# Full-attention stage: the query and key projection ahead of the scores in each turn

### What does this kernel compute?

```python
def _L1_attn_ref(x, Wq, Wk, Wv, Wo, bo):
    b, s, _ = x.shape
    q = (x @ Wq).reshape(b, s, H, DH)
    k = (x @ Wk).reshape(b, s, H, DH)
    v = (x @ Wv).reshape(b, s, H, DH)
    scores = jnp.einsum('bqhd,bkhd->bhqk', q, k) * SCALE
    attn = jax.nn.softmax(scores, axis=-1)
    out = jnp.einsum('bhqk,bkhd->bqhd', attn, v).reshape(b, s, H * DH)
    return out @ Wo + bo
...
x = x + _L0_attn_ref(_layernorm(x, axis=-1), ...)
x = x + _L0_ffn_ref(_layernorm(x, axis=-1), ...)
x = x + _L1_attn_ref(_layernorm(x, axis=-1), ...)
x = x + _L1_ffn_ref(_layernorm(x, axis=-1), ...)
```

### What was edited?

In TensorE's program, `queries_keys` with its two waits moves from behind `scores` to ahead of it. Nothing else changes, and the programs of the other engines are as before.

```diff
@@ -1277,16 +1277,16 @@
                 for t in range(TURNS):
                     g = n * TURNS + t
                     turn_probabilities(g, t % 2)
+                    if left > 0:
+                        wait_past(pe, c_free, unit(n, left, t, False))
+                        if t == 0:
+                            pe.wait_ge(c_xl, n + 2)
+                        queries_keys(bank[7], 1 - s, t).then_inc(c_unit, 1)
                     if t + 2 < TURNS:
                         scores(g + 2, t % 2, s, t + 2)
                     elif left > 0:
                         pe.wait_ge(c_free, unit(n, left, t + 2 - TURNS, False) + 1)
                         scores(g + 2, t % 2, 1 - s, t + 2 - TURNS)
-                    if left > 0:
-                        wait_past(pe, c_free, unit(n, left, t, False))
-                        if t == 0:
-                            pe.wait_ge(c_xl, n + 2)
-                        queries_keys(bank[7], 1 - s, t).then_inc(c_unit, 1)
                     if t == 0:
                         if isinstance(n, int) and n == 0:
                             pe.wait_ge(c_v_ready, 4)
```

### What does the profiler show before the change?

How to read it: one execution, slowest core, us unless ns; L and a number is a source line. 1 busy time by engine, 2 the same in 40 slices (tenths; PEclk the granted TensorE clock), 3 DMA queues, 4 the chain that set the end, 5 groups by cost and what they waited for, 6 DMA issues and landing times.

```text
span 4214.1 us, 120156 instructions
## 1 busy us (share of the span) xinstructions
PE 3886.8 (92%) x48128; PEld 2731.6 (65%) x48128; DVE 3530.9 (84%) x5537; ACT 2636.9 (63%) x5550; POOL 2380.4 (56%) x2045
## 2 busy tenths in 40 slices
PE   3457998999995999999999999999999999999998
PEld 1225776777774676766766676677767667676665
DVE  6875556777776999999999999999998999999896
ACT  3543335666664666676667666666666666766665
POOL 0111001000002887888878788888888788888785
PEclk7768999999997999999999999999999999999999
DMA  3000000000001333233332333233332333333332
GB/s 104 0 0 1 1 1 1 1 0 0 0 0 41 74 93 82 62 84 91 77 77 67 83 86 82 68 78 95 72 82 62 89 83 78 74 72 80 83 81 63
DMA packets 264483, 238.95 MB, mean 57 GB/s; under 512 B 31524, under 2 KB 260136, under 8 KB 263208
## 3 DMA queue, kind: packets, MB, share of 16 engines
q1 hardware_dynamic: 263976, 231.82, 23.6%
HBM read 26.20 MB, written 4.19 MB: 7 GB/s over the span
## 4 chain that ended last, share of the span: by engine, by line
PE 72%; DVE 13%; ACT 6%; issue 3%; POOL 2%; SPq 1%; DMA 1%; DVEq 0%; ACTq 0%; POOLq 0%
PE bank L1989 14%; PE bank L1922 13%; PE bank L2007 8%; PE bank L1962 7%; PE bank L2049 5%; PE bank L854 4%; ACT arena L1129 3%; PE bank L1955 2%; PE bank L2062 2%; DVE arena L1016 2%; PE bank L1933 2%; DVE arena L1026 2%; PE bank L1254 1%; PE bank L1245 1%; PE bank L1944 1%
## 5 line engine op out<-in xcount | busy, mean ns | idle before, releaser
L1450 DVE TENSOR_TENSOR arena<-bank,tab 128x1024 f32<-128x1024 f32 x768 | 937.0, 1220 | 178.1 <-ACT arena L1682 110.5
L1845 POOL TENSOR_TENSOR arena<-arena 128x512 f32<-128x512 f32 x768 | 1010.3, 1331 | 50.1 <-DMA arena<-arena 45.0
L1682 ACT ACTIVATE arena<-bank 128x512 f32<-128x512 f32 x768 | 458.2, 597 | 523.3 <-PE bank L1922 514.6
L1922 PE MATMUL bank<-x_split,wqk_split 128*128 128x256 f32 x4608 | 718.8, 299 | 44.4 <-DVE arena L1450 30.3
L1989 PE MATMUL bank<-m_vo,arena 128*32 128x512 f32 x6144 | 753.9, 597 | 2.0 <-DVE arena L1543 1.1
L1922 PEld LDWEIGHTS bank<-x_split,wqk_split 128*128 128x128 f32 x4608 | 604.3, 191 | 188.2 <-issue 97.0
L1853 POOL TENSOR_TENSOR arena<-arena 128x256 f32<-128x256 f32 x768 | 558.3, 737 | 159.6 <-ACT arena L1682 159.1
L1706 ACT ACTIVATE arena<-bank 128x512 f32<-128x512 f32 x768 | 457.2, 596 | 182.2 <-PE bank L1989 178.8
L1862 POOL TENSOR_TENSOR arena<-arena 128x1024 f32<-128x1024 f32 x192 | 372.1, 1938 | 240.1 <-DVE arena L1498 240.1
L1187 POOL TENSOR_TENSOR x_all<-x_all,arena 128x256 f32<-128x256 f32 x16 | 11.6, 726 | 835.6 <-DVE arena L1008 835.6
L1868 POOL TENSOR_TENSOR arena<-arena 128x1024 f32<-128x1024 f32 x192 | 372.1, 1939 | 123.2 <-DVE arena L1511 123.2
(11 more groups left out here) (258 smaller groups left out, 7127.8 us busy)
## 6 DMA issues: line engine op xcount, KB each, us to landing
arena<-arena SPq DMA_DIRECT2D x1536, 128.0 KB, 2.5
wqk_stage<-in_wqk SPq DMA_DIRECT2D x6, 1024.0 KB, 8.7
out_x<-x_all SPq DMA_DIRECT2D x7, 512.0 KB, 5.1
wvt<-in_wvt SPq DMA_DIRECT2D x6, 512.0 KB, 4.9
wo<-in_wo SPq DMA_DIRECT2D x6, 512.0 KB, 6.0
arena<-in_wbh SPq DMA_DIRECT2D x1, 2048.0 KB, 9.7
w<-in_w SPq DMA_DIRECT2D x6, 341.0 KB, 5.5
wqk_stage<-out_x SPq DMA_DIRECT2D x2, 512.0 KB, 5.8
```

The lines of the kernel that those rows point to most:

```text
L1450: nc.vector.tensor_tensor(d_t[c % KS].rearrange("p k h t -> p k (h t)"), bank[c % 2][:, :].unsqueeze(1).to_broadcast([P, 2, 2 * T]), tab[: ...
L1682: nc.scalar.activation(d_sq[i % 4].rearrange("p h t -> p (h t)"), bank[c % 2][:, :], ACT.Square).then_inc(s_sq, 1)
L1845: nc.gpsimd.tensor_tensor(d_rot[i // 4][:, i % 4, :, :], t[:, :, 0, :], t[:, :, 1, :], ALU.add).then_inc(s_ad, 1)
L1922: last = nc.tensor.matmul(bank[c % 2][:, h * T:(h + 1) * T], wqk_split[:, i, wp, h, :], x_split[:, n % 2, xp, :], start=(q == 0), stop=(q ...
```

### How fast was the old version?

| what | value |
| --- | --- |
| time, median of 3 runs | 4215.03 us (4214.72 to 4215.67) |
| profiled execution, its own time | 4215.98 us |
| its span | 4214.1 us |
| PE busy | 3886.8 us (92%) |
| DVE busy | 3530.9 us (84%) |
| ACT busy | 2636.9 us (63%) |
| POOL busy | 2380.4 us (56%) |
| mean granted TensorE clock | 0.967 of full speed |

### What did the forecast say?

Either TensorE or the loop through VectorE and ScalarE was taken to bound each full-attention turn. Turn 7 delays of 15 us plus 1 us of slight waits, with the later stage unchanged, gave 4231 us, range 4223 to 4239.

### What happened to the run time?

New time over old: 1.0051, so slower.

| what | before | after |
| --- | --- | --- |
| time, median | 4215.58 us (4214.72 to 4216.9, 5 runs) | 4235.6 us (4235.04 to 4239.46, 5 runs) |
| profiled execution, its own time | 4215.98 us | 4235.39 us |
| its span | 4214.1 us | 4233.6 us |
| mean granted TensorE clock | 0.967 | 0.965 |
| last output-projection matmul of the stage starts | 1308.4 us | 1328.0 us |

The changed kernel is slower by 20 us: the ratio to the kernel before is 1.0051, with an interval from 1.004 to 1.0062. The last two lines of the table put all of it inside the full-attention stage; the stage behind it is as long as it was.

What follows compares the result with a forecast made beforehand.

Steps and rivals of the forecast that it cites:

- 14 turns of 1.05 us: Full-attention stage: each of 14 sequences has one turn 7 delayed by 1.05 us, 15 us in all.
- The wait for bank 7 falls on the scores in turn 7: Turn 7: projection first at 941.66 us again, after ScalarE's copies; scores move from 939.70 to about 942.6 us.
- The maximum and the exponentials move by 1.0 to 1.1 us: Turn 7: maximum finds its first bank at about 943.4 us, before 942.36; exponentials behind it move 1.0 to 1.1 us.
- The delay reaches TensorE whole, two turns on: Attend two turns after turn 7 waits for ScalarE, so the 1.0 to 1.1 us delay arrives there whole.
- The rival that had it absorb half: At attend, 0.57 us of idle time swallows half the delay: 14 x 0.5 = 7 us, 4222 us; no separate chance.
- The other turns cost about 1 us in all: Turns after values: slight waits for bank 7, about 60 x 0.02, add 1 us.
- the slight wait the prediction expected: After a turn with values, the projection starts without a wait or up to 0.1 us late, while VectorE empties bank 7.

### Why was the prediction right, and the terms that it had too small or not at all?

The main cause of the loss is turn 7, the last of the eight turns of each sequence. There the projection of queries and keys has to wait until ScalarE has copied the transposed tokens out of bank 7, and the scores, which do not need that bank, now stand behind that wait. They start late, and so do VectorE's maximum and ScalarE's exponentials behind them: 1.37 us a sequence. With that one turn changed alone the kernel took 4241.8 us, and with that one turn put back alone 4215.6 us, beside 4215.47 us of the kernel before on the same chip. The changed kernel takes 4235.6 us.

The prediction was 4231 us, range 4223 to 4239, from 14 turns of 1.05 us and 1 us elsewhere. Point by point:

- **The wait for bank 7 falls on the scores in turn 7: held.** TensorE's idle time ahead of the projection went from 0.82 to 1.88 us, and the projection itself did not start earlier, since ScalarE's copy is behind its exponentials in both kernels.
- **The maximum and the exponentials move by 1.0 to 1.1 us: too small, it is 1.37 us.** This is the term of the sum that was mis-sized. The prediction let the first head's bank be ready 0.8 us after the scores start. The two heads' matmuls run side by side on the two halves of the rows and finish together: the maximum starts 1.16 us behind the scores, when all are done, and it does so also where the matmuls are issued head by head.
- **The delay reaches TensorE whole, two turns on: held.** From the projection in turn 7 to attend (the probabilities times the values) in the next sequence's turn 1, the time grew from 9.59 to 10.96 us, by the same 1.37 us. With turn 7 changed alone it was 10.97 us, and TensorE's idle time ahead of that attend stayed at 0.56 us (before 0.57), so it absorbed nothing: the loop of exponentials, probabilities and maximum bounds these turns. The rival that had it absorb half, 4222 us, fell.
- **The other turns cost about 1 us in all: wrong sign, and small.** With turn 7 put back a sequence takes 40.37 us against 40.55 us before: 0.17 to 0.18 us is saved. It lies in turn 2, which takes 4.60 us from transposes to transposes against 4.76 us. In turns 3 to 5 nothing of it is left: turn 3 takes 4.74 us against 4.75 us. There the projection starts only when VectorE has read the values out of bank 7, in one turn at 928.32 us behind a read that ends at 928.26 us. That is the slight wait the prediction expected, and it costs nothing on balance.
- **The clock: not foreseen.** After 1.88 us without a matmul, in four of the 14 sequences the granted clock fell from 2.4 to 1.2 GHz for a few us, and each time the period was about 1 us longer. Where the idle time was filled with matmuls whose result is not used, none of these long periods was left, and 13 periods took 542.3 us against 545.9 us.

The sum as the traces have it: over 13 periods the changed kernel is longer by 19.3 us, and 13 x 1.19 (1.37 lost, 0.18 saved) = 15.5 us and 4 x 0.97 = 3.9 us give 19.4 us.

The predicted time was off by 4.6 us, and that it was off by no more, and lay inside its range, owes something to luck. The delay was too small by 14 x 0.32 = 4.5 us and the clock was left out with 3.9 us; these two alone would have given 4239.4 us, just outside the range. The saving in turn 2, not foreseen either (14 x 0.18 = 2.5 us), and the 1 us of slight waits that did not come bring it back to 4235.9 us. The step that carries the forecast, scores held up in turn 7 and a delay that is passed on whole, is shown by the runs.

### What carries over to other kernels?

In the program of an engine that takes its work in order, look at each wait and ask what stands behind it: work that can start belongs ahead of work that has to wait, and a single turn of eight where that is reversed set the whole result here. Check the claim at the turn with the latest releaser, not at the typical one. Where a loop through other engines bounds the turn, do not count on idle time of the reordered engine: of a delay put into that loop, TensorE's 0.57 us of idle time absorbed nothing here.

### What was not expected of the hardware?

- Behind an idle time of 1.9 us on TensorE the clock fell in some sequences (4 of 14 with the full change, 5 of 14 with turn 7 changed alone); behind one of 0.8 us at the same place it did not fall from 700 to 1260 us. One fall costs about 1 us here. What sets apart the sequences in which it fell is not shown.
- The score matmuls of two heads, 64 rows each, run in pairs side by side, and both heads finish together, whichever of two orders the program gives: the 8 of a turn take 1.1 us in both. Whether the compiler or the engine makes the pairs is not shown.
- In turn 2 of the changed kernel the projection starts 0.82 us after the start of the transposes ahead of it (922.77 to 923.59 us), while in the kernel before the scores start 0.97 us after them (915.38 to 916.35 us). That is where turn 2 saves nearly all of its 0.16 us.
